# Splitting the first batch of exponentials into two quarters and moving two start-up waits to their first use

**Trace summary.** One profiled execution on the slowest core, in us unless ns is written; L12 is line 12 of the kernel. 1 busy time (PEld: TensorE's weight loads), 2 busy tenths in 40 slices (PEclk: granted clock), 3 DMA queues, 4 the chain that ended last, 5 costly groups with the idle time before them and its releaser, 6 DMA issues.

```text
span 1203.9 us, 36173 instructions
## 1 busy us (share of the span) xinstructions
PE 1126.2 (94%) x13748; PEld 887.3 (74%) x13748; DVE 1006.2 (84%) x2541; ACT 812.0 (67%) x1652; POOL 778.0 (65%) x707
## 2 busy tenths in 40 slices
PE   3598889999999999999999999999999999999997
PEld 1376667868788787868778686878878787878775
DVE  6388889798998889898988889898888989787653
ACT  1784837776776777776777768677677777764442
POOL 2425365678686767678687777868676767735450
PEclk9999999999999999999999999999999999999999
DMA  4000003325153433425144432515344432515500
GB/s 127 19 1 11 2 19 115 114 64 176 39 165 88 139 117 124 121 78 160 52 144 116 131 107 88 171 38 165 88 140 116 126 109 78 164 44 157 167 23 14
DMA packets 129341, 117.83 MB, mean 98 GB/s; under 512 B 13712, under 2 KB 97424, under 8 KB 129168
## 3 DMA queue, kind: packets, MB, share of 16 engines
q1 hardware_dynamic: 120704, 100.14, 27.6%
q0 software_dynamic: 7168, 14.69, 3.9%
q10 hardware_dynamic: 1296, 0.68, 0.3%
HBM read 88.20 MB, written 27.26 MB: 96 GB/s over the span
## 4 chain that ended last, share of the span: by engine, by line
PE 69%; DVE 18%; issue 6%; ACT 3%; POOL 2%; SPq 0%; DVEq 0%; DMA 0%; POOLq 0%; ACTq 0%
PE scan_ps L1463 18%; PE scan_ps L1483 12%; PE y_ps L1502 8%; PE up_ps L1613 8%; PE work L1570 7%; PE work L1509 5%; DVE state L1086 4%; DVE scan_ps L1077 3%; PE scan_ps L1672 3%; DVE h L996 2%; ACT decay L794 2%; PE work L1531 1%; PE scan_ps L1657 1%; PE up_ps L1657 1%; DVE hot L1259 1%
## 5 line engine op out<-in xcount | busy, mean ns | idle before, releaser
L794 ACT ACTIVATE decay<-dt,neg_a 128x256 f32<-128x256 f32 x1024 | 424.9, 497 | 1.0 <-DVE dt L1116 0.5
L1086 DVE TENSOR_SCALAR state<-scan_ps 128x512 f32<-128x512 f32 x512 | 328.8, 683 | 60.3 <-PE scan_ps L1483 57.8
L1077 DVE TENSOR_TENSOR scan_ps<-scan_ps,state 128x512 f32<-128x512 f32 x512 | 331.8, 693 | 54.7 <-PE scan_ps L1463 52.4
L1463 PE MATMUL scan_ps<-ident,decay 128*128 128x128 f32 x2048 | 297.7, 282 | 28.7 <-DVE state L1086 22.9
L1463 PEld LDWEIGHTS scan_ps<-ident,decay 128*128 128x128 f32 x2048 | 223.8, 142 | 88.2 <-DVE state L1086 65.4
L1483 PEld LDWEIGHTS scan_ps<-dtx_tok,b_rows 32*128 32x128 f32 x4096 | 167.3, 186 | 82.1 <-DVE scan_ps L1077 59.6
L1483 PE MATMUL scan_ps<-dtx_tok,b_rows 32*128 32x128 f32 x4096 | 218.6, 296 | 8.9 <-DVE scan_ps L1077 8.8
L1502 PE MATMUL y_ps<-state,c_diag 128*32 128x128 f32 x4096 | 164.9, 279 | 0.0
L611 POOL DMA_INDIRECT slots_in<-h,place x112 | 111.4, 995 | 69.4 <-issue 46.3
L544 POOL TENSOR_TENSOR b_rows<-b_tok,row_mask 128x1024 f32<-128x1024 f32 x64 | 121.4, 1909 | 18.7 <-PE scan_ps L1483 18.7
L562 POOL DMA_INDIRECT yg<-slots_out,place x112 | 108.6, 969 | 38.4 <-issue 32.4
(11 more groups left out here) (191 smaller groups left out, 1510.1 us busy)
## 6 DMA issues: line engine op xcount, KB each, us to landing
w_batch<-in_w_ffn SPq DMA_DIRECT2D x210, 256.0 KB
xg<-slots_in SPq DMA_DIRECT2D x42, 256.0 KB
slots_out<-yo SPq DMA_DIRECT2D x42, 256.0 KB, 3.3
x_in<-in_x SPq DMA_DIRECT2D x64, 64.0 KB, 2.3
x_res<-in_x SPq DMA_DIRECT2D x64, 64.0 KB, 3.2
out_y<-base SPq DMA_DIRECT2D x64, 64.0 KB, 1.8
xg<-slots_in SPq DMA_DIRECT2D x14, 192.0 KB
slots_out<-yo SPq DMA_DIRECT2D x14, 192.0 KB, 2.1
```

The source lines that it names most:

```text
L794: nc.scalar.activation(decay[:, groups, n, :], dt[:, q % 2, tokens].rearrange("p (g b) -> p g b", b=BQ), ACT.Exp, scale=neg_a[:, n:n + 1]) ...
L1077: nc.vector.tensor_tensor(half_of(i), half_of(i), rows_of_state(k + 1, i), ALU.mult).then_inc(decayed, 1)
L1086: nc.vector.tensor_scalar(rows_of_state(k, i), half_of(i), -CLIP, CLIP, ALU.max, ALU.min).then_inc(state_done, 1)
L1463: last = nc.tensor.matmul(scan_ps[:, g // 2, g % 2 * D:(g % 2 + 1) * D], decay[:, at // BQ, :, :].rearrange("p n b -> p (n b)"), ident[:, ...
```

**Timings so far.**

| | us |
|---|---|
| median of three runs | 1206.65 |
| profiled execution, its own time | 1205.61 |
| its span in the profile | 1203.9 |
| PE busy | 1126.2 (94%) |
| DVE busy | 1006.2 (84%) |
| ACT busy | 812.0 (67%) |
| POOL busy | 778.0 (65%) |
| chain that ended last: PE, DVE, ACT | 69%, 18%, 3% |

**Computes.**

```python
mod = (_silu(L0_c) @ L0_wmod).reshape(L0_c.shape[0], 6, 1, -1)
sa, ca, ga, sb, cb, gb = (mod[:, 0], mod[:, 1], mod[:, 2], mod[:, 3], mod[:, 4], mod[:, 5])
ga = (2 * (ga >= 0) - 1) * jnp.maximum(jnp.abs(ga), 0.25)
h = _layernorm(x, axis=-1) * (1 + ca) + sa
x = x + ga * _L0_attn_ref(h, ...)
h = _layernorm(x, axis=-1) * (1 + cb) + sb
x = x + gb * _L0_ffn_ref(h, ...)

# inside the Mamba block, for each token in order
A_bar = jnp.exp(dt_t[:, :, None] * A[None])
B_bar = dt_t[:, :, None] * B_t[:, None, :]
state = jnp.clip(state * A_bar + B_bar * x_t[:, :, None], -10.0, 10.0)
y = jnp.einsum('bn,bdn->bd', C_t, state)
```

**Patch.** ScalarE and TensorE no longer wait for `started` at the end of their set-up; ScalarE waits for it before its first gelu (and, as before, before the first silu of `z`), TensorE before the first count of places. Chunk 0's first 32 exponentials of 256 elements per partition become 64 of 128 elements, all issued at step 7 of round -1: 32 for steps 0 to 3, then 32 for steps 4 to 7. TensorE waits for the first 32 before step 0 and for all 64 before step 4.

```diff
@@ -769,7 +769,6 @@
             nc.scalar.activation(neg_a[:, :], neg_a[:, :], ACT.Exp).then_inc(a_exp, 1)
-            act.wait_ge(started, 1)
 
@@ -781,6 +780,14 @@
+            def first_decays():
+
+                for steps in (slice(0, SPT), slice(SPT, HT)):
+                    for n in range(N):
+                        nc.scalar.activation(decay[:, steps.start * BG:steps.stop * BG, n, :],
+                                             dt[:, 0, steps.start * NB:steps.stop * NB].rearrange("p (g b) -> p g b", b=BQ),
+                                             ACT.Exp, scale=neg_a[:, n:n + 1]).then_inc(decay_made[0], 1)
 
             def decays(half, q, n0, n1):
 
@@ -788,6 +795,10 @@
+                if (half, q) == (0, 0):
+                    if n0 == 0:
+                        first_decays()
+                    return
                 for n in range(n0, n1):
@@ -796,6 +807,8 @@
             def gelu(m, c):
                 n = up_place(m, c)
+                if n == 0:
+                    act.wait_ge(started, 1)
@@ -1437,7 +1450,6 @@
             nc.tensor.matmul(up_ps[1][:, 0:2 * D], cond[:, :], wmod_sb[:, 4 * D:], start=True, stop=True).then_inc(mod_ready, 1)
-            pe.wait_ge(started, 1)
             pe.wait_ge(diag_set, 1)
@@ -1453,8 +1465,12 @@
             def turn_decays(k, q):
 
                 n = T * q + k
-                if k % HT == 0:
-                    pe.wait_ge(decay_made[k // HT], N * (q + 1))
+                if k == 0:
+                    pe.wait_ge(decay_made[0], N * (q + 2) if q >= 1 else N)
+                if k == SPT and q == 0:
+                    pe.wait_ge(decay_made[0], 2 * N)
+                if k == HT:
+                    pe.wait_ge(decay_made[1], N * (q + 1))
@@ -1579,6 +1595,8 @@
             def count_places(c):
 
                 q = c - 2
+                if q == 0:
+                    pe.wait_ge(started, 1)
```

**Estimate beforehand.** It took a serial chain through all engines before the first scan step, then a serial scan with TensorE 94% busy, as the bound. First decays 5.2 us later, perhaps 0.2 given back, made 1211.7 us, range 1209.4 to 1213.3.

**Effect.** The edit hardly moved the run time (+0.49%).

| | before | after |
|---|---|---|
| median of six runs, us | 1206.75 (1205.26 to 1209.26) | 1213.29 (1211.04 to 1215.18) |
| span of the profiled execution, us | 1203.9 | 1211.8 |
| PE busy, us | 1126.2 | 1130.2 |
| ACT busy, us | 812.0 | 817.9 |

The ratio after to before is 1.0049, with a 95% interval of 1.0037 to 1.0061: 5.9 us slower, between 4.5 and 7.4 (the ratio less one, times 1206.75). The medians differ by 6.5 us.

A forecast was written before the change was run, and what follows sets the result against it.

The forecast's parts named there:

- the first decays: Before scan step 0, TensorE's turn of the first decays was to come at about 55.8 us instead of 50.55, 5.2 us later.
- the moved waits: Before the first scan step, TensorE's earlier turn of chunk 0's `h` brings the exponentials to about 35.25 us from 37.36, about 2.1 earlier.
- an exponential of 128 elements: On ScalarE before the scan: 0.295 us each against 0.40 at 256 elements, so 64 narrow ones take 18.9 us.
- the first quarter: Chunk 0's first narrow exponentials, complete at about 44.7 us, but unusable until `dtx0` is copied, ending 54.5, and `h` turned.
- 0.2 us back: At the end of the kernel, perhaps 0.2 us of the late start given back where other engines are further ahead.
- The rival: Chunk 0's narrow exponentials issue at 0.20 us each, scan starts 0.85 us earlier, 1205.8 us; not slower: chances 0.07 within 0.2%, 0.04 faster.

**Why the prediction was right.**

The cause of the loss is the place of one copy behind a queue that the split made longer. The changed kernel issues all 64 narrow exponentials before ScalarE copies `dtx0` out of the PSUM bank `work`, and TensorE may not write `work`, nor go on to the first decays, until that copy. The copy came at 54.04 us instead of 47.74, TensorE stood idle 15.8 us for it, and step 0's decays were turned at 55.37 instead of 50.55. With the copy put between the two quarters and nothing else altered, the decays were turned at 47.27 and the kernel took 1.0004 (0.9994 to 1.0014) times the kernel before, against 1.0049 (1.0037 to 1.0061) for the change. The copy's 6.3 us are a sum of three: it now stands behind all exponentials and not behind 26 of 32, about 2.4 us; the exponentials ahead of it are twice as many and narrow, 5.9 us (18.70 against 12.79); and the moved waits give 2.0 us back.

Point by point:

- The prediction said that the moved waits bring the exponentials forward by 2.1 us. They came 2.0 us earlier, and a kernel with only the waits moved was 2.5 us faster (1.3 to 3.7). Right.
- It said that an exponential of 128 elements costs 0.295 us in a row, taken from four silu activations of that width, against 0.40 us at 256, so 18.9 us for 64. It was 0.292 us and 18.7 us. Right. The Trainium skill (ScalarE: Activation LUTs, What ACT_TABLE_LOAD costs) says that an activation has a fixed part, 186 ns plus about 93 ns for a per-partition operand, besides 0.833 ns per element, and that neighbours overlap by about 93 ns: an estimate by that page is 0.293 us at 128 elements and 0.399 at 256. The traces agree, with 0.292 and 0.40 us.
- It said that the first quarter, ready early, helps nothing, because the copy of `dtx0` and the turn of the next `h` stand before it. Right: with the split alone TensorE waited the same 15.8 us for the copy, and the kernel was 7.6 us slower (5.1 to 10.0); its profiled execution, without half-speed stretches in the scan, had a span 5.3 us longer. Width and order are both needed for the whole loss: with 32 wide exponentials ahead of the same copy, and the waits moved, it came at 48.27 and the kernel was 2.8 us faster (1.2 to 4.4). Width without the order still costs about 3 us, as the kernel with the copy between the quarters (1.0004) against the one with only the waits moved (0.9979) shows.
- It put the first decays 5.2 us later and 0.2 us back, 5.0 in sum. They were 4.8 us later, as TensorE began them 0.9 us after the turn of `h` instead of the 1.2 assumed, and the turn itself came 0.1 us earlier; by step 2 the scan was 4.64 us later. That much stayed to the end. That a late start stays whole is not sure, though: with the split alone, 7.1 us at the first decays were 5.07 at step 2, because TensorE came to full speed sooner there. The measured loss is 5.9 us (4.5 to 7.4), so 4.64 lies inside it.
- It left out half-speed stretches of TensorE. In the profiled execution of the change two of them added about 3.2 us, the first 2.13. They do not follow from the 15.8 us of idle alone, since the profiled execution with the split alone had that idle and none of them; and the kernel with only the waits moved, with the old 8 us of idle, had them too (a mean of 0.95 from 108 to 172 us). Whether they are more frequent in the changed kernel was not settled; the measured loss does not need it. The Trainium skill (TensorE: Matmul & The Clock Gate, HAM oscillation — how this bites in real kernels) names idle gaps of TensorE as what brings the clock down. The traces agree for the start of the kernel: with the waits moved the granted clock was 0.50 from 30 to 50 us, where TensorE was busy for 7.83 of 20 us. They do not show it for the stretches in the scan: the step from 95.83 us before and its twin from 100.48 us after follow the same gap of 1.07 us, and only the second ran at half speed.
- The rival, that narrow exponentials cost half of the wide ones, and the time is then 1205.8 us, is out: 0.292 us is 73% of 0.40.

The forecast was 1211.7 us. The range of 1209.4 to 1213.3 us held the median of 1213.29 only just, and that is luck: the sum had no term for the half-speed stretches, and one execution's stretches were worth 3.2 us. By the ratio the time is 1212.6 us (1206.65 times 1.0049). The kernel before was at 1206.75 beside it, so no drift explains the high median. The 1.9 us between the shift of 4.64 and the 6.54 between the medians are of the size of the half-speed stretches; how much of them is chance is open.

**What to carry to other kernels.**

Splitting an operation to have its first part early helps only if everything that the consumer does before that part also comes early. Follow the consumer's own order back: here a copy on the same engine, of no account by itself (0.37 us), freed the buffer that the consumer needed first, and belonged between the parts. Price the split by the spacing of neighbours at both widths (0.40 against 0.292 us), and remember that freeing one such copy may uncover the next: with the first one moved forward, the copy of `h` held TensorE until 54.75 us.

**What the hardware showed.**

In these profiles the granted clock reads 1.00 until the trace's first record of it, even where TensorE is slow. In the kernel before, that record stands at 58.8 us, and the page shows full speed from 0 us; but a product of 512 columns took 2.07 us at 23.9 us, where the same product took 1.02 us at 72.6 us in the changed kernel. In the changed kernel the first record stands at 63.3 us, with the split alone at 60.6. In the execution with only the waits moved it comes early, and the same start of the kernel is recorded at half speed. Two of its stretches, 30 to 50 and 50 to 58 us (columns as above):

```profile
30.00:50.00 20.00, 7.83 (x22) 4.64 (x23) 4.72 (x19) 17.38 (x41) 12.36 (x9) 0.50 0.10 27
50.00:58.00 8.00, 7.97 (x49) 5.71 (x47) 4.18 (x6) 2.80 (x8) 1.05 (x2) 0.50 0.01 2
```

So the mean clock of an execution cannot be compared between profiles without looking where it was low: this one, at 0.979, took 1205.18 us, and that of the kernel before, at 0.999, took 1205.61 us.
